# Layer norm inside a fused attention block: a chain of small instructions put in another order on three engines

## The edit

No instruction is added or removed on any engine; their order changes, in the prologue alone. ScalarE: the logarithm and exponential that give tile 2's deviation (`rstd(2)`) stands between the two halves of tile 3's squares and no longer behind both, and `row_rstd(7)` ahead of the eviction of V 12. TensorE: units can be left at every fourth chunk; `by_token(2)` moves from the middle of unit V 7 to ahead of `mean_parts(4)`, `by_token(1)` and `by_token(3)` by half a unit later, `spread(5)` moves a quarter of a unit later, `spread(6)` a quarter earlier, and `spread(7)` is divided: the mean is spread in the middle of V 13 as before, the deviation in the middle of V 14. VectorE: `scale(0)` and `scale(1)`, the multiplications of tiles 0 and 1, are divided in halves and placed between the `centre_tokens` of tiles 2 and 3; `row_moments(7, 0)` goes ahead of the eviction of K 2.

```diff
@@ -444,14 +444,14 @@
                 e.tensor_mul(dst[:, s * 512:(s + 1) * 512], bank(4 + m % 4), rb_s[:, s * 512:(s + 1) * 512]
                              ).then_inc(s_kq, 1)
 
-            def scale(i):
+            def scale(i, halves=(0, 1)):
 
                 e.wait_ge(t_pro, (6, 6, 12, 12, 17, 17, 22, 22)[i])
                 e.wait_ge(a_rstd, i + 1)
                 if i not in BY_ROW:
                     e.wait_ge(a_sq, 2 * i + 2)
                 e.wait_ge(s_cen, 2 * i + 2)
-                for half in range(2):
+                for half in halves:
                     by = token_rows(rb_s, 2 * i + half, NC_) if i in SPLIT else rows(rb_s, i)
                     e.tensor_mul(xchunks(i, half), xchunks(i, half), by).then_inc(s_xn, 1)
 
@@ -460,21 +460,25 @@
             square_parts(0)
             square_parts(1)
             by_token(0)
+            evict_kq("K", 0)
             by_token(1)
-            evict_kq("K", 0)
             centre_tokens(4)
             evict_kq("Q", 0)
+            scale(0, (0,))
             centre_tokens(5)
+            scale(0, (1,))
             centre_tokens(6)
             square_parts(2)
+            scale(1, (0,))
             centre_tokens(7)
+            by_token(2)
             mean_parts(4)
-            by_token(2)
+            scale(1, (1,))
             square_parts(3)
             centre(4)
             row_moments(5, 0)
+            evict_kq("K", 1)
             by_token(3)
-            evict_kq("K", 1)
             square_parts(4)
             row_moments(5, 1)
             evict_kq("Q", 1)
@@ -483,14 +487,12 @@
             by_token(4)
             row_moments(6, 0)
             row_moments(6, 1)
-            scale(0)
             diagonals(6)
             centre(6)
+            row_moments(7, 0)
             evict_kq("K", 2)
-            row_moments(7, 0)
             diagonals(7)
             centre(7)
-            scale(1)
             scale(2)
             scale(3)
             evict_kq("K", 3)
@@ -580,14 +582,13 @@
 
             e.activation(warm_s[:], c_s[:, 2:3], AF.Exp, bias=c_s[:, 2:3]).then_inc(a_warm, 1)
 
-            def square(i):
-                for half in range(2):
-                    e.wait_ge(s_cen, 2 * i + half + 1)
-                    if i >= 2:
-                        e.wait_ge(t_s1, i - 1)
-                    o, q = i * XT + half * (XT // 2), (i % 2) * XT + half * (XT // 2)
-                    e.activation(sq_s[:, q:q + XT // 2], xn_s[:, o:o + XT // 2], AF.Square,
-                                 bias=c_s[:, 2:3]).then_inc(a_sq, 1)
+            def square(i, half):
+                e.wait_ge(s_cen, 2 * i + half + 1)
+                if i >= 2:
+                    e.wait_ge(t_s1, i - 1)
+                o, q = i * XT + half * (XT // 2), (i % 2) * XT + half * (XT // 2)
+                e.activation(sq_s[:, q:q + XT // 2], xn_s[:, o:o + XT // 2], AF.Square,
+                             bias=c_s[:, 2:3]).then_inc(a_sq, 1)
 
             def rstd(i):
                 e.wait_ge(t_s2, i + 1)
@@ -638,17 +639,21 @@
                         e.wait_ge(a_rt, BY_ROW.index(t // 2) + 1)
                     e.activation(vbuf(0, t), bank(4 + m % 4), AF.Copy, scale=r_s[:, t:t + 1]).then_inc(a_ev, 1)
 
-            square(0)
-            square(1)
+            for i in range(2):
+                square(i, 0)
+                square(i, 1)
             rstd(0)
             rstd(1)
             evict_v(0, 1, 2, 3)
-            square(2)
-            square(3)
+            square(2, 0)
+            square(2, 1)
+            square(3, 0)
             rstd(2)
+            square(3, 1)
             evict_v(4, 5)
             rstd(3)
-            square(4)
+            square(4, 0)
+            square(4, 1)
             evict_v(6, 7)
             row_rstd(5)
             rstd(4)
@@ -658,10 +663,10 @@
             evict_v(11)
             spread_rstd(6)
             last_row_moments()
-            evict_v(12)
             row_rstd(7)
+            evict_v(12, 13)
             spread_rstd(7)
-            evict_v(13, 14, 15)
+            evict_v(14, 15)
 
             def recip(h):
 
@@ -781,12 +786,16 @@
                                     start=True, stop=True)
                 last.then_inc(t_r, 1)
 
-            def spread(i):
+            def spread_mean(i):
 
                 n = BY_ROW.index(i)
                 e.wait_ge(s_mean, means_before(i))
                 e.wait_ge(s_dm, 2 * n + 2)
                 e.matmul(bank(1)[:, 0:TW], lhsT=ones_s[:], rhs=dm_s[:], start=True, stop=True).then_inc(t_m2, 1)
+
+            def spread_dev(i):
+
+                n = BY_ROW.index(i)
                 if n == 0:
                     e.wait_ge(s_sp, 10)
                 else:
@@ -816,7 +825,7 @@
                     last = e.matmul(out, lhsT=xtok(c, t), rhs=wv(c), start=(c == 0), stop=(c == NC_ - 1))
                     if c == NC_ - 1:
                         last.then_inc(t_pro, 1)
-                    if c == 7:
+                    if c % 4 == 3 and c < NC_ - 1:
                         yield
 
             def pro_kq(kind, s):
@@ -828,10 +837,15 @@
                     last = e.matmul(two(out, s), lhsT=w(0, c), rhs=xslice(c, s), start=(c == 0), stop=(c == NC_ - 1))
                     if c == NC_ - 1:
                         last.then_inc(t_pro, 1)
-                    if c == 7:
+                    if c % 4 == 3 and c < NC_ - 1:
                         yield
 
-            def both(unit):
+            def quarters(unit, n):
+
+                for _ in range(n):
+                    next(unit)
+
+            def rest(unit):
                 for _ in unit:
                     pass
 
@@ -866,64 +880,69 @@
                 if part == 2:
                     variance(1)
             e.wait_ge(d_wk[0], 16)
-            both(pro_kq("K", 0))
-            by_token(1)
+            rest(pro_kq("K", 0))
             e.wait_ge(d_wq[0], 16)
             unit = pro_kq("Q", 0)
-            next(unit)
+            quarters(unit, 2)
+            by_token(1)
             mean_tokens(4)
-            both(unit)
+            rest(unit)
             unit = pro_v(4)
-            next(unit)
+            quarters(unit, 2)
             mean_tokens(5)
-            both(unit)
+            rest(unit)
             unit = pro_v(5)
-            next(unit)
+            quarters(unit, 2)
             mean_tokens(6)
-            both(unit)
+            rest(unit)
             square_parts(2)
             unit = pro_v(6)
-            next(unit)
+            quarters(unit, 2)
             variance(2)
             mean_tokens(7)
-            both(unit)
+            rest(unit)
+            by_token(2)
             mean_parts(4)
             unit = pro_v(7)
-            next(unit)
-            by_token(2)
+            quarters(unit, 2)
             square_parts(3)
             mean(4)
-            both(unit)
+            rest(unit)
             variance(3)
-            both(pro_kq("K", 1))
+            rest(pro_kq("K", 1))
+            unit = pro_kq("Q", 1)
+            quarters(unit, 2)
             by_token(3)
-            unit = pro_kq("Q", 1)
-            next(unit)
             square_parts(4)
-            both(unit)
+            rest(unit)
             unit = pro_v(8)
-            next(unit)
+            quarters(unit, 2)
             variance(4)
-            both(unit)
-            spread(5)
+            rest(unit)
             unit = pro_v(9)
-            next(unit)
+            quarters(unit, 1)
+            spread_mean(5)
+            spread_dev(5)
             by_token(4)
-            both(unit)
-            both(pro_v(10))
-            both(pro_v(11))
+            rest(unit)
+            rest(pro_v(10))
+            rest(pro_v(11))
             unit = pro_kq("K", 2)
-            next(unit)
-            spread(6)
-            both(unit)
-            both(pro_v(12))
+            quarters(unit, 1)
+            spread_mean(6)
+            spread_dev(6)
+            rest(unit)
+            rest(pro_v(12))
             unit = pro_v(13)
-            next(unit)
-            spread(7)
-            both(unit)
-            both(pro_v(14))
-            both(pro_kq("K", 3))
-            both(pro_v(15))
+            quarters(unit, 2)
+            spread_mean(7)
+            rest(unit)
+            unit = pro_v(14)
+            quarters(unit, 2)
+            spread_dev(7)
+            rest(unit)
+            rest(pro_kq("K", 3))
+            rest(pro_v(15))
 
             def base(j, s, out):
```

## The program it belongs to

```python
def _layernorm(x, eps=1e-5):
    m = jnp.mean(x, axis=-1, keepdims=True)
    v = jnp.var(x, axis=-1, keepdims=True)
    return (x - m) / jnp.sqrt(v + eps)

xn = _layernorm(x)                      # x: (4, 2048, 2048) float32
# attention: 16 heads of 128
q, k, v = heads(xn @ Wq.T), heads(xn @ Wk.T), heads(xn @ Wv.T)
probs = softmax(einsum('bhqd,bhkd->bhqk', q, k) * 128 ** -0.5)
attn = merge_heads(einsum('bhqk,bhkd->bhqd', probs, v)) @ Wo.T
# feed-forward: base product, and a rank-16 adapter of the expert (of 8) with the largest router logit
base = xn @ W_base.T + b_base
h = einsum('bsd,erd->bser', xn, A) * onehot(argmax(xn @ router_W.T))
out = x + attn + base + 2.0 * einsum('bser,eor->bso', h, Bw)
```

## The kernel as it stood

| | |
|---|---|
| time before, median of 2 runs | 1058.25 us (1057.84 to 1058.67) |
| profiled execution's own time | 1058.09 us |
| its span, slowest core (core 7) | 1056.5 us |
| spans of the 8 cores | 1054.6 to 1056.5 us |
| granted TensorE clock, all cores | 1.000 |
| PE busy | 1036.9 us (98%) |
| DVE busy | 370.1 us (35%) |
| ACT busy | 362.6 us (34%) |

### One profiled run, no edit

How to read it: one execution, slowest core, us unless ns; L and a number is a source line. 1 busy time by engine, 2 the same in 40 slices (tenths; PEclk the granted TensorE clock), 3 DMA queues, 4 the chain that set the end, 5 groups by cost and what they waited for, 6 DMA issues and landing times.

```text
span 1056.5 us, 14354 instructions; the slowest of 8 cores (1054.6 to 1056.5 us)
## 1 busy us (share of the span) xinstructions
PE 1036.9 (98%) x5081; PEld 480.9 (46%) x5081; DVE 370.1 (35%) x580; ACT 362.6 (34%) x342; POOL 54.4 (5%) x106
## 2 busy tenths in 40 slices
PE   4999999999999999999999999999999999999998
PEld 2444444444444444444444444444446444444445
DVE  2268733333333333333334343344446211011011
ACT  3354334344343434343434434355456300000000
POOL 4010100000000000000000000001000000000000
PEclk9999999999999999999999999999999999999999
DMA  9999630202053020202520211212522187676731
GB/s 132 168 165 169 104 65 1 40 1 41 6 79 70 7 40 2 41 1 41 80 40 1 41 18 23 40 41 39 82 41 41 21 180 154 147 156 141 148 92 40
DMA packets 32852, 72.30 MB, mean 68 GB/s; under 512 B 3216, under 2 KB 15760, under 8 KB 32400
## 3 DMA queue, kind: packets, MB, share of 16 engines
q0 software_dynamic: 14688, 54.57, 32.0%
q1 hardware_dynamic: 13344, 8.43, 3.0%
q10 hardware_dynamic: 4752, 8.39, 2.1%
HBM read 117.55 MB, written 8.39 MB: 119 GB/s over the span
## 4 chain that ended last, share of the span: by engine, by line
PE 96%; DMA 2%; DVE 1%; issue 0%; ACT 0%; POOL 0%; DVEq 0%; ACTq 0%; POOLq 0%
PE PPJ L959 20%; PE PPJ L978 16%; PE PAV L1033 10%; PE P L1016 10%; PE PPJ L968 10%; PE P L933 5%; PE P L1090 5%; PE PPJ L933 3%; PE PPJ L1090 3%; PE PAV L1090 2%; PE PAV L933 2%; PE PPJ L816 2%; DMA w_s<-wv 2%; PE PAV L816 2%; PE PAV L828 1%; PE PPJ L828 1%
## 5 line engine op out<-in xcount | busy, mean ns | idle before, releaser
L682 ACT ACTIVATE p_s<-P,c_s 128x1024 bf16<-128x1024 f32 x256 | 284.6, 1113 | 395.9 <-PE P L1016 332.5
L959 PE MATMUL PPJ<-xn_s,w_s 128*128 128x512 bf16 x960 | 228.1, 379 | 0.0
L509 DVE TENSOR_TENSOR sum_s<-sum_s,p_s 128x1024 bf16<-128x1024 bf16 x240 | 164.5, 685 | 107.8 <-ACT p_s L682 107.2
L978 PE MATMUL PPJ<-w_s,xn_s 128*128 128x512 bf16 x768 | 179.5, 379 | 0.0
L1016 PE MATMUL P<-q_s,k_s 128*128 128x512 bf16 x512 | 152.3, 379 | 0.0
L1033 PE MATMUL PAV<-p_s,v_s 128*128 128x512 bf16 x512 | 151.9, 379 | 0.2 <-DVE attn_s L514 0.2
L959 PEld LDWEIGHTS PPJ<-xn_s,w_s 128*128 128x128 bf16 x960 | 93.9, 98 | 113.3
L978 PEld LDWEIGHTS PPJ<-w_s,xn_s 128*128 128x128 bf16 x768 | 75.2, 98 | 90.6
L968 PE MATMUL PPJ<-xn_s,w_s 128*128 128x512 bf16 x480 | 113.9, 379 | 0.0
L1016 PEld LDWEIGHTS P<-q_s,k_s 128*128 128x128 bf16 x512 | 49.9, 98 | 60.6 <-issue 0.9
L1033 PEld LDWEIGHTS PAV<-p_s,v_s 128*128 128x128 bf16 x512 | 49.7, 98 | 58.9 <-issue 1.1
(11 more groups left out here) (132 smaller groups left out, 589.8 us busy)
## 6 DMA issues: line engine op xcount, KB each, us to landing
xn_s<-x POOLq DMA_DIRECT2D x16, 512.0 KB, 26.8
w_s<-wk POOLq DMA_DIRECT2D x16, 512.0 KB, 6.8
w_s<-wq POOLq DMA_DIRECT2D x16, 512.0 KB, 8.9
w_s<-wb POOLq DMA_DIRECT2D x16, 512.0 KB, 6.5
w_s<-wo POOLq DMA_DIRECT2D x16, 512.0 KB, 7.7
y<-v_s ACTq DMA_DIRECT2D x31, 256.0 KB, 3.9
w_s<-wv POOLq DMA_DIRECT2D x15, 512.0 KB, 13.1
v_s<-x SPq DMA_DIRECT2D x16, 256.0 KB, 4.0
```

The costliest lines, as they stand in the source:

```text
L509: e.tensor_add(sumbuf(h), sumbuf(h), pbuf(g)).then_inc(s_coll, 1)
L682: e.activation(pbuf(g), PS[turn(h, t) % 2][:], AF.Exp, bias=c_s[:, 0:1], scale=SCALE).then_inc(a_turn, 1)
L959: last = e.matmul(two(out, idx), lhsT=wk(h + 1, c), rhs=xslice(c, idx), start=(c == 0), stop=(c == NC_ - 1))
L978: last = e.matmul(out, lhsT=xtok(c, idx), rhs=wv(c), start=(c == 0), stop=(c == NC_ - 1))
```

## Forecast, written ahead of the run

The prediction took TensorE to bound the kernel (96% of the last-ending chain of waits). Gain: 2.5 us of waits less 0.15 less 0.57 is 1.8 us, giving 1056.5 us, range 1055.4 to 1058.0.

## On the chip

Run time stayed within half a per cent, down by 0.18%.

| | before | after |
|---|---|---|
| time, median | 1058.28 us (41 runs) | 1056.18 us (42 runs) |
| ratio | | 0.9982, 95% interval 0.9976 to 0.9987 |
| profiled execution's own time | 1058.09 us | 1056.42 us |
| its span, slowest core | 1056.5 us | 1054.8 us (core 1) |
| PE busy | 1036.9 us | 1037.5 us |

The kernel is faster by 2.1 us, 0.2%: clear of noise, and far inside 2%. The medians are over all runs, of which 11 before and 8 after were slow ones, more than 4% longer, while the ratio counts the fast runs alone.

The account below looks back on a forecast made before the run.

Parts of the forecast that it names:

- three waits in the prologue: TensorE's waits for tiles 2, 6 and 7 would go: 2.00 us, estimated 2.5 us counted between starts.
- Tile 2: TensorE's 1.01 us wait for tile 2's deviation would go, the deviation being formed ahead of ScalarE's 2.00 us square.
- The squares of tile 3: TensorE's matmuls right behind ScalarE's squares of tile 3 may now wait 0.1 to 0.2 us; 0.15 us taken off.
- Tile 6: Moving the 2.36 us scale(0) on VectorE and spreading four chunks earlier would cover the 0.31 us wait for centred x.
- Tile 7: TensorE's 0.68 us wait for the diagonal of deviations counted as gone; V 14 would newly wait 0.57 us for VectorE's subtraction.
- The rest: Nothing behind the prologue takes the gain back; half multiplications, about 1.2 us each, fit VectorE's 2 us gaps between centrings.

## Review

### Why the prediction was right, and the terms that were off

The prediction gave 1056.5 us (1055.4 to 1058.0) and the kernel took 1056.18 us against 1058.28 us. It forecast 1.8 us of gain; the measured 2.1 us are the 2.05 us by which the stretch from unit K 0 to the first score matmul became shorter, 73.24 to 71.19 us, the same on the eight cores within 0.08 us. The mechanism held; two small terms were off in the same direction, and one term was counted without its cause.

**The main cause.** TensorE bounds the kernel (busy for 98% of the span), and the change takes from it three waits in the prologue, of 1.01, 0.31 and 0.68 us, and adds one of 0.42 us. The largest part is tile 2's deviation, 1.18 us from the start of one group of matmuls to the next: with ScalarE forming it behind both squares of tile 3 again, and nothing else put back, the 1.01 us wait came back, the stretch was 72.48 us and no longer 71.19 us, and the kernel took 1056.94 us. Between starts the three waits were worth 1.18, 0.47 and 0.86 us, 2.51 us in all, where the prediction had estimated 2.5 us.

**Tile 2 (held).** The prediction said that tile 2's deviation stood behind a 2.00 us square on ScalarE and would be ready in time in front of it. It did: on core 1 it was ready at 60.1 us and used at 61.46 us. ScalarE was idle there in any case, waiting for tile 3's centred x.

**The squares of tile 3 (missed, 0.15 us).** The prediction took 0.15 us off because the squares' matmuls might now wait for ScalarE. From the eight chunks' start to the squares' matmuls it took 1.83 us (62.14 to 63.97) against 1.73 us of chunks, which looks like 0.10 us of such a wait. But the same 0.10 us stands in front of a squares group that surely had its data. Timeline of PE before, core 7, at tile 2's squares, which ScalarE had ended at 53.86 us:

```profile
54.03 1.89 PE L816 MATMUL PPJ<-w_s,xn_s 128*128 128x512 bf16 x8
55.85 0.62 PE L761 MATMUL P<-attn_s,mean_s 128*32 128x256 bf16 x16
56.40 1.90 PE L816 MATMUL PAV<-w_s,xn_s 128*128 128x512 bf16 x8
58.14 0.38 PE L771 MATMUL P<-attn_s,comb_s 128*128 128x256 bf16 x2
```

From 54.03 to 55.85 is 1.82 us; from 56.40 to 58.14, where a group with full 128x128 weights follows, 1.74 us. So it is a price of going over to a group with weights of another shape (128x32, or one row), paid before the change as well, and no wait shows beyond it. There was no room left, though: ScalarE ended the last square of tile 3 at 63.81 us (61.81 and 2.00 us), 0.16 us ahead of the matmuls on it, and between ScalarE's end of the deviation and TensorE's start on it, where TensorE waited before the change, 0.15 us passed (64.39 to 64.54 us). A later square would have been a wait, so that the term came to nothing is in part luck.

**Small steps of TensorE (missing from the sum, 0.1 us).** Before, by_token(3) and the squares of tile 4 stood apart among full-width chunks and each paid the 0.1 us; after, they stand side by side and pay it once. That is the 0.11 us gained between the squares' matmuls of tile 3 (`square_parts(3)`) and V 8, 10.53 to 10.42 us. No run took this part back alone. Together with the 0.15 us that was taken off and did not come it turns the predicted 1.8 us into the 2.05 us of the traces, to the hundredths that single steps can be read to. "TensorEngine Tiling (Array Packing)" of the Trainium skill, Key Properties, says that a change of tiling mode drains TensorE. The trace agrees in so far as 0.1 us passes on the way into a 128x32 group; that a drain is what fills it, these runs don't show.

**Tile 6 (held, with a condition).** The prediction said that moving the 2.36 us multiplication away and spreading four chunks earlier would cover what its centring lacked. It did: from K 2 to V 12 took 3.67 us, 4.14 us before. The two go together. With the multiplications at their old places and the earlier spread kept, TensorE waited 0.81 us for the diagonals, the step took 4.86 us, and the kernel 1057.05 us. Before the change the multiplication delayed nothing by itself: VectorE had both diagonals of tile 6 formed at 90.93 us, 0.59 us ahead of the spread at 91.52 us. Timeline of DVE before, core 7, the later of the two:

```profile
90.52 0.41 DVE L435 TENSOR_SCALAR dr_s<-eye_s,r_s 128x128 bf16<-128x128 bf16 x2
```

So by the traces it is the earlier spread that gives the 0.47 us, and the moved multiplication is what makes room for it; no run has the multiplications moved and the spread at its old place.

**Tile 7 (the new wait held; the old wait's end was not explained).** The prediction said that V 14 would have to wait 0.57 us for VectorE's subtraction of tile 7's mean. Start to start it lost 0.58 us: 2.31 us passed from 97.83 to 100.14 us, for eight chunks of 1.73 us, and 0.42 us of it is shown as idle. With the mean spread four chunks earlier the wait was gone and the kernel took 1055.57 us, so it was this chain. The prediction counted the old 0.68 us wait as gone without saying why, so that it came true speaks for no step of its reasoning. It isn't the division of the spread: with mean and deviation again side by side no wait came back, and the stretch was 0.11 us shorter still. What is left of the change there is the earlier forming of the diagonals, with ScalarE's `row_rstd(7)` and VectorE's `row_moments(7, 0)` ahead of two evictions; this part was not undone by itself; how much of it is whose is read from the traces alone. Timeline of DVE before, core 7:

```profile
94.84 0.68 DVE L444 TENSOR_TENSOR k_s<-PAV,attn_s 128x512 bf16<-128x512 f32 x1
95.44 2.46 DVE L414 BATCH_NORM_STATS2 bn_s<-attn_s 128x6 f32<-128x512 bf16 x4
98.00 0.26 DVE L418 BATCH_NORM_AGGREGATE mv_s<-bn_s 128x2 f32<-128x24 f32 x1
98.51 0.42 DVE L431 TENSOR_SCALAR dm_s<-eye_s,mv_s 128x128 bf16<-128x128 bf16 x2 [0.24 <-DVE mv_s L418]
99.26 0.65 DVE L435 TENSOR_SCALAR dr_s<-eye_s,r_s 128x128 bf16<-128x128 bf16 x2 [0.33 <-ACT r_s L624]
```

The same after, core 1:

```profile
93.06 2.47 DVE L414 BATCH_NORM_STATS2 bn_s<-attn_s 128x6 f32<-128x512 bf16 x4
...
96.41 0.41 DVE L431 TENSOR_SCALAR dm_s<-eye_s,mv_s 128x128 bf16<-128x128 bf16 x2
96.89 0.42 DVE L435 TENSOR_SCALAR dr_s<-eye_s,r_s 128x128 bf16<-128x128 bf16 x2
98.17 0.42 DVE L375 CAST attn_s<-P 128x256 bf16<-128x256 f32 x1 [0.87 <-PE P L794]
98.77 2.36 DVE L380 TENSOR_TENSOR xn_s<-xn_s,attn_s 128x2048 bf16<-128x2048 bf16 x2 [0.17 <-DVE attn_s L375]
```

Both diagonals are formed at 97.31 us, 0.41 us ahead of the mean's matmul at 97.72; before the change the second was formed at 99.91 us, 0.8 us behind it (99.11). Of these 1.21 us, 0.99 us is that `row_moments(7, 0)` began 4.66 us ahead of that matmul and no longer 3.67 us: 0.60 us because the eviction of K 2 no longer stands ahead of it, and 0.39 us because tile 6's centring, spread four chunks earlier, ended earlier too. ScalarE's move gave little by itself: `row_rstd(7)` began 0.21 us behind VectorE's moments both before (98.26 and 98.47 us) and after (95.89 and 96.10 us). Nor was it the multiplications: with them at their old places the diagonals were formed at 97.99 us, still 0.39 us ahead of the mean's matmul at 98.38 us.

**The rest (held).** The half multiplications of 1.22 us each held no centring: from K 0 to `mean_parts(4)` the time is unchanged but for the 0.13 us of `by_token(2)`, now ahead of it (22.04 and 22.17 us). No transfer held TensorE in the stretch, and from the first score matmul to the end the kernel takes 944.2 to 944.3 us, 944.2 to 944.4 us before.

### What to carry to other kernels

When one engine bounds the kernel, list its waits, and for each the chain that feeds it start to start; what a reordering gives is the sum of these waits less the waits that the new places open, and here this came within 0.3 us of the measured 2.05 us. Check a consumer's new place together with its producer's: the spread moved four chunks earlier cost 0.72 us while its input was not moved too, and gained 0.47 us with it. Before crediting a new order for a wait that is gone, undo it alone: the division of tile 7's spread, which looked like the cure, cost 0.11 us.

### What the runs showed of the hardware

Between full-width matmuls a small group with weights of 128x32 or of one row cost 0.1 us on its way in, beyond its own matmuls and with its data ready (1.82 us for eight chunks of 1.73 us ahead of a 128x32 group, 3.54 us for sixteen chunks of 3.45 us ahead of a one-row group); two such groups side by side paid it once. Ahead of the small groups with full 128x128 weights nothing of the kind shows (1.74 us for eight chunks).

TensorE's clock fell in the start of one core. In the profiled run after the change, core 1 had TensorE idle for 2.01 us until 22.02 us, and the following eight matmuls took 3.49 us, where core 0 took 2.17 us. The eight matmuls there are full-width ones, the same on both cores. Windows of core 1 (stretch, length, PE, PEld, DVE, ACT, POOL busy, granted clock, DMA share, GB/s):

```profile
22.00:24.00 2.00, 1.99 (x5) 0.78 (x6) 1.00 (x1) 2.00 (x2) 0.00 (x0) 0.50 1.10 182
24.00:26.00 2.00, 2.00 (x8) 0.75 (x7) 0.00 (x0) 1.86 (x1) 0.00 (x0) 0.68 1.00 172
26.00:40.00 14.00, 14.00 (x95) 6.37 (x94) 1.86 (x5) 3.23 (x6) 0.00 (x0) 1.00 1.05 169
```

The granted clock of 0.50 is the 1.2 GHz level; it is back at 2.4 GHz (1.00) from 26 us on. From those eight matmuls to K 0 core 1 took 17.39 us and core 0 took 16.09 us, so the lower clock cost 1.30 us, and without it core 1 would not have been the slowest core of that run. Idle time alone doesn't settle when this happens: core 6 of the same run had TensorE idle for 2.30 us until 16.19 us, and its next eight matmuls took 1.87 us, as on the other cores. Among the runs after the change that took less than 1058 us, the three longest, 1057.58, 1057.61 and 1057.75 us, each had one core with a mean granted clock of 0.998 and a span of 1056.0 or 1056.2 us, while no core at 0.999 or 1.000 had a span over 1054.9 us in any of them; whether the clock fell at the same place there isn't shown, as these runs have no trace. It is no part of the 2.05 us, which are counted from K 0 on.
